# Moving the last item's softmax division out of the attention block and into the output projection of a two-layer transformer kernel

## The chip, the cores and the metric

The kernel runs as one program on one core of a Trainium2 chip. The metric is the device time of one execution in microseconds (us): the median of several executions. A profiled execution gives the span from its first to its last instruction, and the trace in which single instructions are read. TensorE (PE) does matrix products, VectorE (DVE), ScalarE (ACT) and GpSimd (POOL) do elementwise work, and SyncE (SP) issues the transfers (DMAs).

## The reference

Two transformer layers run one after the other over x of shape (2, 1024, 512): 2 batch entries, 1024 tokens, 512 features. Both have the same attention skeleton, with 16 heads of 32 features, a causal mask, and an output projection with a bias, a gate and a residual:

```python
w = jax.nn.softmax(scores, axis=-1)
oh = jnp.einsum('bhst,bhtd->bhsd', w, v)
...
o = oh.transpose(0, 2, 1, 3).reshape(Bx, Sx, Ex)
out = o @ Wo.T + bo
...
x = x + ga * _L0_attn_ref(h, ...)
h = _layernorm(x, axis=-1) * (1 + cb) + sb
```

Layer 0 has a latent attention and then a mixture of 8 experts, layer 1 a plain attention and then a gated feed-forward net with a Hadamard transform. The change touches both layers between the attention and the next layer norm, nowhere else.

## The kernel before

The program is a row of blocks. A block holds one instruction stream for each engine, and all five engines meet at its end before any goes on (the meeting shows in the trace as a branch at the block's own line, L697 for attention). The order within a stream is as written; semaphores carry the dependences between engines.

**Attention** (`attention`, from L659) works through `NI` = 8 items, 4 groups of features (four heads each) for each of the 2 batch entries; items 0 to 3 are batch entry 0, items 4 to 7 are entry 1. An item has two halves p (two heads each). For a half, PE computes scores twice (once for the row maxima, L832, once for the exponentials, L867), ACT takes the exponentials (L945), POOL masks the diagonal blocks (L758), and PE multiplies by the values (L857). The values carry a block of ones, so the same product also gives each row's sum: ACT stores both (`store`, L922) and SP's `result` (L708) sends the unnormalised outputs into `q_all` and the row sums into `k_all`.

**The division** of such an output (`share`, L1011) is done by DVE for one item and one half c of the columns (tokens c*512 to c*512+511) at a time: two reciprocals and two multiplications of 128x256. Then ACT rounds the quotient to the matmul format (`high_part`, L928, into `o_hi`) and POOL subtracts to get the remainder (`low_part`, L761, into `o_lo`). For items 0 to 5 both column halves, and for item 6 the first, are done within later items. What is left for the end of the block is the second half of item 6 and both halves of item 7 (L1049 to L1055). There too the projection's matrix Wo, loaded by `ld.load` (L1070), is split into `wo_hi` by ACT (L1079) and `wo_lo` by DVE (L1083). SP loads the residual x in four pieces of 1 MB (`load_x`, L1073) and then waits until the results have landed (L731).

**The projection** (`output_projection`, L1087) runs over `NT` = 16 groups n of 128 tokens: 0 to 7 are batch entry 0, 8 to 15 entry 1. A group is 12 matmuls (4 blocks of features times hi*hi, hi*lo, lo*hi) into one of 4 PSUM banks. After group 0 PE computes the bias through Wo into bank 4 (another 12 matmuls), to which DVE adds `bo` ("shift", L1136). For each group DVE adds the shift (L1142, "sum") and multiplies by the gate (L1144, "gate"), POOL adds the result to x (L1159, "add"), and DVE takes the statistics of the token group three before (L1148). SP loads `bo`, broadcast to 128 partitions, at the block's start, and then, in layer 1, W2 into the place of `k_all` (`load_w2`), in layer 0 expert weights.

In layer 0 a small block that clears semaphores (`renew`) lies between attention and projection, in layer 1 nothing.

Of the kernel before, what the change touches and what calls it, by code (L numbers as in the profile page):

```python
# [620 lines left out]
HP = 2  # L621
STEPS = [(c, tb) for c in range(NH) for tb in range(4 * c + 4)]
# [36 lines left out]
def attention(nc, ctx, t, sem, psum, q_all, k_all, v_all, stack_at, name, o_lo, o_hi, ld):  # L659
# [20 lines left out]
    s_res = [sem(f"{name}_res{p}") for p in range(2)]  # L680
    (s_seen, s_split, s_ve, s_init, s_s1, s_max, s_nm, s_mt, s_row, s_s2, s_exp, s_sel, s_pv, s_od, s_nch) = (sem(f"{name}_{n}") for n in (
         "seen", "split", "ve", "init", "s1", "max", "nm", "mt", "row", "s2", "exp", "sel", "pv", "od", "nch"))
    s_inv, s_div, s_ohi, s_olo = (sem(f"{name}_{n}") for n in ("inv", "div", "ohi", "olo"))
    NI = B * KC
    DMAS = 12
    CUT = 2
    PIECE = QC // CUT
# [9 lines left out]
    with nc.Block() as block:  # L697
        @block.sync
        def _(sp):
            def stack(i, p):  # L700
                sp.wait_ge(s_split, i * 6 + 6)
                for r, (x, y) in enumerate(((qh, kh), (qh, kl), (ql, kh))):
                    for part, to in ((x, qs[p]), (y, ks[p])):
                        for a in range(HP):
                            src = part[64 * p + HD * a:64 * p + HD * a + HD, :].bitcast(F32)
                            sp.dma_start(to[HD * r:HD * r + HD, a, :].bitcast(F32), src).then_inc(s_st[p], 16)

            def result(i, p):  # L708
# [24 lines left out]
        @block.gpsimd  # L733
        def _(pool):
# [25 lines left out]

            def low_part(i, c):  # L761
                pool.wait_ge(s_ohi, i * NH + c + 1)
                part = slice(c * QC, (c + 1) * QC)
                nc.gpsimd.tensor_tensor(o_lo[:, i, part], q_all[:, i, part], o_hi[:, i, part].bitcast(F32),
                                        ALU.subtract).then_inc(s_olo, 1)
# [13 lines left out]
            def body(i, first, last):  # L779
                for s in range(4):  # L780
                    select(i, 0, s)
                if not first:
                    pool.wait_ge(s_pv, item_base(i, 0, NSTEP))
                values(i, 1)
                if not last:
                    for q in range(2):
                        pool.wait_ge(s_st[q], i * (16 * DMAS) + 16 * DMAS)
                    high(i + 1)
                    for c in range(2):
                        low(i + 1, q_all, qh, ql, c)  # L790
                for s in range(8, NSTEP):
                    select(i, 0, s)
                    if not last and s < 10:
                        low(i + 1, k_all, kh, kl, s - 8)
                if i >= 2:
                    low_part(i - 2, 1)
                for s in range(4):
                    select(i, 1, s)
                if not last:
                    pool.wait_ge(s_pv, item_base(i, 1, NSTEP))  # L800
                    values(i + 1, 0)
                for s in range(8, NSTEP):
                    select(i, 1, s)
                if i >= 1:
                    low_part(i - 1, 0)
# [5 lines left out]
            low_part(NI - 2, 1)  # L811
            low_part(NI - 1, 0)
# [101 lines left out]
        def _(act):  # L914
# [13 lines left out]
            def high_part(i, c):  # L928
                act.wait_ge(s_div, (i * NH + c + 1) * CUT)
                part = slice(c * QC, (c + 1) * QC)  # L930
                nc.scalar.activation(o_hi[:, i, part], q_all[:, i, part], ACT.Copy).then_inc(s_ohi, 1)

            def item(i, p, prev, nxt):
                for s, (c, tb) in enumerate(STEPS):
                    at = max(0, tb * P - c * QC)
                    if s == 9 and p == 0 and i >= 2:
                        high_part(i - 2, 1)
                    if s == 9 and p == 1 and i >= 1:
                        high_part(i - 1, 0)
# [29 lines left out]
            ld.high(nc.scalar)  # L969
            high_part(NI - 2, 1)  # L970
            for c in range(NH):
                high_part(NI - 1, c)

        @block.vector
        def _(dve):
# [35 lines left out]
            def share(i, c):  # L1011
                for p in range(2):
                    dve.wait_ge(s_res[p], (i + 1) * 64)
                for u in range(CUT):
                    part = slice(c * QC + u * PIECE, c * QC + (u + 1) * PIECE)
                    nc.vector.reciprocal(k_all[:, i, part], k_all[:, i, part]).then_inc(s_inv, 1)  # L1016
                for u in range(CUT):
                    part = slice(c * QC + u * PIECE, c * QC + (u + 1) * PIECE)
                    dve.wait_ge(s_inv, (i * NH + c) * CUT + u + 1)
                    nc.vector.tensor_tensor(q_all[:, i, part], q_all[:, i, part], k_all[:, i, part],  # L1020
                                            ALU.mult).then_inc(s_div, 1)

# [11 lines left out]
            def body(i, last):  # L1034
                for it, nxt in (((i, 0), (i, 1)), ((i, 1), None if last else (i + 1, 0))):
                    maxima(*it, N_AHEAD, N_S1)
                    if it[1] == 0 and i >= 2:
                        share(i - 2, 1)
                    if it[1] == 1 and i >= 1:
                        share(i - 1, 0)  # L1040
# [12 lines left out]
            part = slice(QC, 2 * QC)  # L1053
            nc.vector.tensor_tensor(o_lo[:, NI - 1, part], q_all[:, NI - 1, part], o_hi[:, NI - 1, part].bitcast(F32),
                                    ALU.subtract).then_inc(s_olo, 1)  # L1055
# [3 lines left out]
class ProjectionLoads:  # L1059


    def __init__(self, t, name, layer, d_Wo, d_bo, x, x_src):
# [14 lines left out]
    def high(self, act):  # L1077
        act.wait_ge(self.s_w, 16)
        act.activation(self.wo_hi[:, :, :], self.wo[:, :, :], ACT.Copy).then_inc(self.s_whi, 1)  # L1079

    def low(self, dve):
        dve.wait_ge(self.s_whi, 1)
        dve.tensor_tensor(self.wo_lo[:, :, :], self.wo[:, :, :], self.wo_hi[:, :, :].bitcast(F32),  # L1083
                          ALU.subtract).then_inc(self.s_wlo, 1)


def output_projection(nc, ctx, t, sem, psum, o_lo, o_hi, ld, layer, name, prefetch=None, late=None, late_load=None):  # L1087
# [10 lines left out]
    with nc.Block() as block:  # L1098
        @block.sync
        def _(sp):  # L1100
            sp.dma_start(bo[:, :], ld.d_bo.rearrange("(o n) -> o n", o=1).broadcast_to([P, D])).then_inc(s_b, 16)
            if prefetch is not None:
                prefetch(sp)
# [6 lines left out]
        def _(pe):  # L1110
            for n in range(NT):
                b, q = divmod(n, QB)
                if n >= 4:
                    pe.wait_ge(s_sum, n - 3)
                for k in range(KC):
                    for r, (o, w) in enumerate(((o_hi, wo_hi), (o_hi, wo_lo), (o_lo, wo_hi))):
                        mm = nc.tensor.matmul(psum[n % 4][:, :], o[:, b * KC + k, q * P:(q + 1) * P], w[:, k, :],
# [11 lines left out]
        def _(dve):  # L1129
# [8 lines left out]
            for n in range(NT):  # L1138
                dve.wait_ge(s_ps, n + 1)
                if n >= TMPS:  # L1140
                    dve.wait_ge(s_add, n - TMPS + 1)
                nc.vector.tensor_tensor(tmp[n % TMPS][:, :], psum[n % 4][:, :], shift[:, :], ALU.add).then_inc(s_sum, 1)  # L1142
# [9 lines left out]

        @block.gpsimd
# [790 lines left out]
def build(nc, d, d_const, d_out):  # L1944
    ctx = ExitStack()
    with ctx:
# [9 lines left out]
        def sem(name):  # L1956
# [7 lines left out]
                     for n in ("w", "b", "whi", "wlo", *(f"x{g}" for g in range(NT // 4)))] for layer in range(2)]  # L1964
        psum = [ctx.enter_context(nc.psum_tensor(f"bank{i}", [P, QC], F32)) for i in range(8)]
# [85 lines left out]
        ld = ProjectionLoads(t, "op0", 0, d["L0_attn_Wo"], d["L0_attn_bo"], x, d_x)  # L2051
        o_lo, o_hi = at("o_lo_l0", [P, B * KC, S], FR, 32), at("o_hi_l0", [P, B * KC, S], FR, 96)
        attention(nc, ctx, t, sem, psum, q_all, k_all, v_all, 0, "at0", o_lo, o_hi, ld)
# [17 lines left out]
        ld = ProjectionLoads(t, "op1", 1, d["L1_attn_Wo"], d["L1_attn_bo"], x, d_res)  # L2071
        o_lo, o_hi = at("o_lo_l1", [P, B * KC, S], FR, 0), at("o_hi_l1", [P, B * KC, S], FR, 96)
        attention(nc, ctx, t, sem, psum, q_all, k_all, v_all, 32, "at1", o_lo, o_hi, ld)
# [71 lines left out]
```

## Time and profile before

| | us |
|---|---|
| median of 3 runs | 2260.11 (2253.68 to 2260.18) |
| profiled execution, its own time | 2254.91 |
| its span, first to last instruction | 2253.1 |
| PE busy | 1908.5 (85% of the span) |
| DVE busy | 1288.0 (57%) |
| ACT busy | 789.4 (35%) |
| POOL busy | 471.5 (21%) |

The mean granted clock of TensorE is 0.914 of full speed. PE is the engine with the most work, but a share of busy time says nothing of one place: around the projections one must look at the timeline. Busy time of an engine beside a busy PE costs nothing; an idle PE with nothing else that could fill it is time lost one to one. Layer 0's projection runs from 616.95 to about 669 us of the span, layer 1's from 1584.59 to about 1638 us.

### The profile page before, as it was taken

The page shows a single profiled execution, that of the slowest core. Times are in us where ns is not written, and L with a number is a line of the kernel's source. Part 1 is how long each engine was busy: PE and PEld are TensorE (multiplying, and loading weights), DVE is VectorE, ACT ScalarE, POOL GpSimd, SP SyncE. Part 2 cuts the span into 40 slices and gives each one's busy share as a digit, 9 for nine tenths or more (in the row PEclk, how much of TensorE's full clock was granted, in tenths as well). Part 3 has the DMA queues.
Part 4 walks back from the last instruction along what each step waited for, and adds up shares of the span by engine and source line. Part 5 has one row for each costly group of instructions (what it writes and reads, how often), then busy time and mean ns, then how long its engine had stood idle before and what let it go on. Part 6 is the DMA issues. An engine that isn't in the chain of part 4 may idle for free. (4 is left out here: it accounts for less than half of the span.)

```text
span 2253.1 us, 26102 instructions
## 1 busy us (share of the span) xinstructions
PE 1908.5 (85%) x8744; PEld 1330.1 (59%) x8744; DVE 1288.0 (57%) x2723; ACT 789.4 (35%) x1502; POOL 471.5 (21%) x622
## 2 busy tenths in 40 slices
PE   4586999999686899867979999997837999999996
PEld 1464555544364677636855455453716888888885
DVE  3456577777566444463335777776684444444443
ACT  0213555655405355403005655665014122211110
POOL 0000334333130333200002333332300111111111
PEclk7687999999897799988988999999868999999998
DMA  9002333434334466651022433434211000000001
GB/s 310 10 1 57 75 75 85 103 78 105 123 141 162 144 208 213 233 220 66 1 47 48 112 75 77 111 76 119 110 75 57 29 29 4 25 28 28 28 1 75
DMA packets 82028, 200.75 MB, mean 89 GB/s; under 512 B 26864, under 2 KB 27376, under 8 KB 79088
## 3 DMA queue, kind: packets, MB, share of 16 engines
q1 hardware_dynamic: 75664, 178.73, 26.7%
q0 software_dynamic: 6240, 20.45, 2.7%
q8 instruction: 67, 1.10, 0.2%
q14 instruction: 57, 0.47, 0.1%
HBM read 100.83 MB, written 31.20 MB: 59 GB/s over the span
## 5 line engine op out<-in xcount | busy, mean ns | idle before, releaser
L945 ACT ACTIVATE at_pt<-bank 128x512 f32<-128x512 f32 (+3 forms) x768 | 325.1, 495 | 242.2 <-PE bank L867 241.2
L985 DVE CUSTOM_DVE_ANT_0 bank<-bank,neg_row 128x128 f32<-128x128 f32 (+3 forms) x512 | 242.0, 512 | 164.5 <-PE bank L832 164.0
L832 PE MATMUL bank<-at_ks,at_qs 96*128 96x512 f32 (+3 forms) x768 | 268.1, 393 | 52.8 <-DMA at_ks<-at_kh 32.0
L857 PE MATMUL bank<-at_pt,at_ve 128*64 128x512 f32 (+3 forms) x1536 | 295.8, 507 | 0.0
L867 PE MATMUL bank<-at_qs,at_ks 128*128 128x512 f32 (+3 forms) x768 | 270.9, 393 | 28.3 <-ACT at_pt L945 25.7
L867 PEld LDWEIGHTS bank<-at_qs,at_ks 128*128 128x128 f32 x768 | 141.8, 195 | 173.1 <-issue 75.1
L758 POOL TENSOR_SCALAR_AFFINE_SELECT at_pt<-at_pt 128x256 f32<-128x256 f32 x256 | 104.0, 407 | 523.5 <-ACT at_pt L945 521.9
L832 PEld LDWEIGHTS bank<-at_ks,at_qs 96*128 96x128 f32 x768 | 150.7, 201 | 103.8 <-issue 32.6
L1726 PE MATMUL bank<-h_l1b_hi,ffn_whi 128*128 128x512 f32 x512 | 199.9, 391 | 9.8 <-DVE h_l1b_lo L1854 9.8
L1726 PE MATMUL bank<-h_l1b_hi,ffn_wlo 128*128 128x512 f32 x512 | 199.7, 390 | 0.0
L1726 PE MATMUL bank<-h_l1b_lo,ffn_whi 128*128 128x512 f32 x512 | 199.7, 390 | 0.0
L989 DVE TENSOR_REDUCE at_raw<-bank 128x1 f32<-128x512 f32 x256 | 167.4, 685 | 49.0 <-PE bank L832 45.8
L1866 POOL TENSOR_TENSOR ffn_hidlo<-ffn_hid,ffn_hidhi 128x512 fp32r<-128x512 f32 x64 | 82.6, 1290 | 513.1 <-ACT ffn_hidhi L1775 513.1
L857 PEld LDWEIGHTS bank<-at_pt,at_ve 128*64 128x64 f32 x1536 | 95.2, 139 | 128.1 <-issue 96.5
L1771 ACT ACTIVATE ffn_act<-bank 128x512 f32<-128x512 f32 x64 | 38.3, 598 | 368.2 <-PE bank L1726 368.2
L1808 DVE TENSOR_TENSOR ffn_hid<-ffn_act,bank 128x512 f32<-128x512 f32 x64 | 44.0, 687 | 205.6 <-ACT ffn_act L1771 205.5
L1726 PEld LDWEIGHTS bank<-h_l1b_hi,ffn_whi 128*128 128x128 f32 x512 | 96.5, 188 | 30.0 <-issue 10.0
L1726 PEld LDWEIGHTS bank<-h_l1b_lo,ffn_whi 128*128 128x128 f32 x512 | 96.5, 188 | 20.1
L1726 PEld LDWEIGHTS bank<-h_l1b_hi,ffn_wlo 128*128 128x128 f32 x512 | 96.4, 188 | 20.0
L1016 DVE RECIPROCAL k_l<-k_l 128x256 f32<-128x256 f32 x64 | 107.4, 1719 | 0.0
L1824 DVE TENSOR_TENSOR ffn_tmp<-bank,gate 128x512 f32<-128x512 f32 x128 | 79.5, 683 | 48.8 <-PE bank L1741 48.8
L1556 DVE TENSOR_TENSOR moe_wolo<-moe_wo,moe_wohi 128x1024 fp32r<-128x1024 f32 x39 | 47.8, 1225 | 95.0 <-ACT moe_wohi L1437 95.0
(321 smaller groups left out, 3454.1 us busy)
## 6 DMA issues: line engine op xcount, KB each, us to landing
moe_wo<-in_L_ffn_wo SPq DMA_DIRECT2D x39, 512.0 KB, 4.2
at_qs<-at_qh SPq DMA_DIRECT2D x128, 128.0 KB, 2.3
at_ks<-at_kh SPq DMA_DIRECT2D x128, 128.0 KB, 2.4
wmod_ring<-in_L_wmod SPq DMA_DIRECT2D x12, 1024.0 KB, 13.6
at_ks<-at_kl SPq DMA_DIRECT2D x64, 128.0 KB, 2.4
at_qs<-at_ql SPq DMA_DIRECT2D x64, 128.0 KB, 2.4
k_l<-at_res SPq DMA_DIRECT2D x64, 128.0 KB, 2.4
moe_wi<-in_L_ffn_wi SPq DMA_DIRECT2D x8, 1024.0 KB, 9.2
```

What stands on the lines that cost most here:

```text
L758: nc.gpsimd.affine_select(here, here, pattern=[[0, HP], [1, P]], compare_op=ALU.is_ge, fill=0.0, base=0, channel_multiplier=-1).then_inc(s ...
L832: nc.tensor.matmul(bank(n, u)[:, 0:cols], qs[n % 2][0:3 * HD, a, q * P:(q + 1) * P], ks[n % 2][0:3 * HD, a, c * QC:c * QC + cols], start=T ...
L857: mm = nc.tensor.matmul(POD[c][64 * a:64 * a + 64, at:QC], ve[p][:, tb, a, :], pt[s % PTS][:, a, at:QC], start=(tb == 0), stop=(tb == 4 * ...
L867: nc.tensor.matmul(PS2[u % 3][:, at:QC], ks[p][:, a, tb * P:(tb + 1) * P], qs[p][:, a, c * QC + at:(c + 1) * QC], start=True, stop=True).t ...
L945: nc.scalar.activation(pt[s % PTS][:, a, at:QC], PS2[u % 3][:, at:QC], ACT.Exp).then_inc(s_exp, 1)
L985: nc.vector.tensor_tensor_reduce(out=here, in0=here, in1=t.neg_row[:, QC - n:QC], scale=-1.0, scalar=3e38, op0=ALU.add, op1=ALU.min, accum ...
L989: nc.vector.tensor_reduce(raw[:, p, u:u + 1], here, AX.X, ALU.max, negate=True).then_inc(s_max, 1)
L1016: nc.vector.reciprocal(k_all[:, i, part], k_all[:, i, part]).then_inc(s_inv, 1)
L1556: tt(wo_lo[j % 3][:, :, :].rearrange("p c d -> p (c d)"), wo_raw[j % 3][:, :], wo_hi[j % 3][:, :, :].rearrange("p c d -> p (c d)").bitcast ...
L1726: mm = nc.tensor.matmul(bank[c][:, :], w[:, k, col], z[:, T, k, :], start=(k == 0 and r == 0), stop=(k == KC - 1 and r == 2))
L1824: nc.vector.tensor_tensor(tmp[:, sub, :], ACC[sub][:, :], t.gate[:, layer, 1, T // NH, :], ALU.mult).then_inc(s_tmp, 1)
L1866: nc.gpsimd.tensor_tensor(hid_lo[c][:, :], hid[c][:, :], hid_hi[c][:, :].bitcast(F32), ALU.subtract).then_inc(s_lo, 1)
```

## The change

The end of the attention block loses the division of item 7, and all rounding that follows from it. Of the division of item 6's second half DVE's part stays in attention; its `high_part` and `low_part` go to the start of the projection. Wo's split moves from the end of the block into DVE's stream, right after the last `share` within the items, and DVE now does both steps. In the projection, DVE divides item 7 (`ld.share`) before groups 1 and 3, ACT and POOL follow, POOL's `low_part` standing before its adds of groups 3 and 5. PE starts with batch entry 0, which needs items 0 to 3 alone, and waits for the last items' parts before groups 8 and 12. It has seven banks in place of four. SP no longer waits for the results at the end of attention; in the projection it waits for the whole division before it loads W2 or the experts into `k_all`'s place. The pieces of `ProjectionLoads` are the former local functions, moved into a class with semaphores that outlive the block.

```diff
@@ attention, SP
             sp.wait_ge(s_s2, NI * 2 * N_S2)
             ld.load_x(sp)
-            for p in range(2):
-                sp.wait_ge(s_res[p], NI * 4 * 16)
@@ attention, POOL, end
             body(NI - 1, False, True)
-            low_part(NI - 2, 1)
-            low_part(NI - 1, 0)
@@ attention, ACT, end
             store(NI - 1, 1, 1)
-            ld.high(nc.scalar)
-            high_part(NI - 2, 1)
-            for c in range(NH):
-                high_part(NI - 1, c)
@@ attention, DVE, end
             body(NI - 1, True)
-            ld.low(nc.vector)
-            share(NI - 2, 1)
-            share(NI - 1, 0)
-            share(NI - 1, 1)
-            dve.wait_ge(s_ohi, NI * NH)
...
+            ld.split(nc.vector)
+            ld.share(nc.vector, NI - 2, 1)
@@ ProjectionLoads
+    def split(self, dve):
+        dve.wait_ge(self.s_w, 16)
+        dve.tensor_copy(self.wo_hi[:, :, :], self.wo[:, :, :]).then_inc(self.s_whi, 1)
         dve.wait_ge(self.s_whi, 1)
         dve.tensor_tensor(self.wo_lo[:, :, :], self.wo[:, :, :], self.wo_hi[:, :, :].bitcast(F32),
                           ALU.subtract).then_inc(self.s_wlo, 1)
...
@@ output_projection
-    vbb_hi, vbb_lo = (t.at(f"{name}_vbb_{n}", [P, KC, P], FR, 172 + 2 * i) for i, n in enumerate(("hi", "lo")))
+    vbb_hi, vbb_lo = (t.at(f"{name}_vbb_{n}", [P, KC, P], FR, 146 + 2 * i) for i, n in enumerate(("hi", "lo")))
     TMPS = 4
+    RING = psum[0:4] + psum[5:8]
@@ SP
             sp.dma_start(bo[:, :], ld.d_bo.rearrange("(o n) -> o n", o=1).broadcast_to([P, D])).then_inc(s_b, 16)
+            sp.wait_ge(ld.s_div, NI * NH * CUT)
             if prefetch is not None:
@@ PE
-                if n >= 4:
-                    pe.wait_ge(s_sum, n - 3)
+                if n == 0:
+                    pe.wait_ge(ld.s_wlo, 1)
+                    pe.wait_ge(ld.s_olo, (NI - 1) * NH - 1)
+                if b == B - 1 and q % 4 == 0:
+                    pe.wait_ge(ld.s_olo, (NI - 1) * NH + q // 4 + 1)
+                if n >= len(RING):
+                    pe.wait_ge(s_sum, n - len(RING) + 1)
@@ DVE
             for n in range(NT):
+                if n in (1, 3):
+                    ld.share(nc.vector, NI - 1, n // 2)
                 dve.wait_ge(s_ps, n + 1)
@@ ACT
+            ld.high_part(nc.scalar, NI - 2, 1)
+            for c in range(NH):
+                ld.high_part(nc.scalar, NI - 1, c)
@@ POOL
+            ld.low_part(nc.gpsimd, NI - 2, 1)
             for n in range(NT):
+                if n in (3, 5):
+                    ld.low_part(nc.gpsimd, NI - 1, n // 5)
```

DVE's stream before, layer 1, from the last division within the items (`k_l` is `k_all`, the row sums; `q_l` is `q_all`) through the end of attention (L697) to the projection's first gate:

```order
L1016 RECIPROCAL k_l_12905<-k_l_12905 128x256 x2
L1020 TENSOR_TENSOR q_l_12904<-q_l_12904,k_l_12905 128x256 x2
L1083 TENSOR_TENSOR op_wo_lo<-op_wo,op_wo_hi 128x2048
...
L1054 TENSOR_TENSOR o_lo_l_13682<-q_l_12904,o_hi_l_13683 128x512
L697 UNCONDITIONAL_BRANCH
...
L1136 TENSOR_TENSOR op_shift<-bank,op_bo 128x512
L1142 TENSOR_TENSOR op_tmp_19303<-bank,op_shift 128x512
L1144 TENSOR_TENSOR op_tmp_19303<-op_tmp_19303,gate 128x512
```

Three divisions stand where the first "..." is. The same stream now, to the first group with statistics:

```order
L1057 TENSOR_TENSOR q_l_12907<-q_l_12907,k_l_12908 128x256 x2
L1043 CAST op_wo_hi<-op_wo 128x2048
L1045 TENSOR_TENSOR op_wo_lo<-op_wo,op_wo_hi 128x2048
L1053 RECIPROCAL k_l_12908<-k_l_12908 128x256 x2
L1057 TENSOR_TENSOR q_l_12907<-q_l_12907,k_l_12908 128x256 x2
L696 UNCONDITIONAL_BRANCH
...
L1139 TENSOR_TENSOR op_tmp_19276<-op_tmp_19276,gate 128x512
L1053 RECIPROCAL k_l_12908<-k_l_12908 128x256 x2
L1057 TENSOR_TENSOR q_l_12907<-q_l_12907,k_l_12908 128x256 x2
L1136 TENSOR_TENSOR op_tmp_19277<-bank,op_shift 128x512
```

One division and the split of Wo stand ahead of the block's end, and two divisions stand between the projection's groups (the second before group 3). POOL's stream in layer 1's projection, now, from the block's start to the add of group 5:

```order
L696 UNCONDITIONAL_BRANCH
L1154 UNCONDITIONAL_BRANCH
L1068 TENSOR_TENSOR o_lo_l_13681<-q_l_12907,o_hi_l_13682 128x512
L1163 TENSOR_TENSOR x_l1b<-x_l1b,op_tmp_19276 128x512
L1163 TENSOR_TENSOR x_l1b<-x_l1b,op_tmp_19277 128x512
L1163 TENSOR_TENSOR x_l1b<-x_l1b,op_tmp_19278 128x512
L1068 TENSOR_TENSOR o_lo_l_13681<-q_l_12907,o_hi_l_13682 128x512
L1163 TENSOR_TENSOR x_l1b<-x_l1b,op_tmp_19279 128x512
L1163 TENSOR_TENSOR x_l1b<-x_l1b,op_tmp_19276 128x512
L1068 TENSOR_TENSOR o_lo_l_13681<-q_l_12907,o_hi_l_13682 128x512
L1163 TENSOR_TENSOR x_l1b<-x_l1b,op_tmp_19277 128x512
```

Before, its last remainders stood ahead of L697 and only the 16 adds behind it. Three remainders (L1068) now stand in front of or between adds.

## Rows read from the trace of the kernel before

**Rows 1.** Waits, 1560 to 1640 us: engine, instruction, releaser: total, times, longest

```profile
PE bank L1117 <- PEq L697: 18.1, 1, 18.1
...
SPq L697 <- PEq L697: 12.4, 1, 12.4
```

**Rows 2.** Timeline, layer 1, end of attention: start, duration, engine, line, [idle before]

```profile
1564.11 2.37 PE L857 MATMUL bank<-at_pt,at_ve 128*64 128x512 f32 x16
...
1567.15 1.14 SPq L713 DMA_DIRECT2D q_l<-at_res  x2
...
1568.95 2.29 DVE L1083 TENSOR_TENSOR op_wo_lo<-op_wo,op_wo_hi 128x2048 fp32r<-128x2048 f32 x1 [14.14 <-ACT op_wo_hi L1079]
1569.61 2.17 SPq L1075 DMA_DIRECT2D x_l1b<-x_mid  x4
1571.16 3.35 DVE L1016 RECIPROCAL k_l<-k_l 128x256 f32<-128x256 f32 x2
1574.44 0.69 DVE L1020 TENSOR_TENSOR q_l<-q_l,k_l 128x256 f32<-128x256 f32 x2
...
1583.58 0.69 DVE L1054 TENSOR_TENSOR o_lo_l<-q_l,o_hi_l 128x512 fp32r<-128x512 f32 x1 [0.70 <-ACT o_hi_l L931]
1584.55 0.33 SPq L1101 DMA_DIRECT2D op_bo<-in_L_attn_bo  x1
...
1584.59 0.77 PE L1117 MATMUL bank<-op_wo_hi,o_hi_l 128*128 128x512 f32 x1 [18.11 <-PEq L697]
...
1593.05 0.69 DVE L1136 TENSOR_TENSOR op_shift<-bank,op_bo 128x512 f32<-128x512 f32 x1 [7.30 <-PE bank L1124]
```

**Rows 3.** Timelines of PE, SP and DVE, layer 0, the same place

```profile
596.03 2.37 PE L857 MATMUL bank<-at_pt,at_ve 128*64 128x512 f32 x16
...
601.53 2.82 SPq L1075 DMA_DIRECT2D x_l0b<-in_L_attn_x  x4
...
615.51 0.69 DVE L1054 TENSOR_TENSOR o_lo_l<-h_l0a,o_hi_l 128x512 fp32r<-128x512 f32 x1 [0.69 <-ACT o_hi_l L931]
...
616.95 0.76 PE L1117 MATMUL bank<-op_wo_hi,o_hi_l 128*128 128x512 f32 x1 [18.54 <-PEq L2023]
...
624.58 0.69 DVE L1136 TENSOR_TENSOR op_shift<-bank,op_bo 128x512 f32<-128x512 f32 x1 [6.48 <-PE bank L1124]
...
665.38 0.69 DVE L1142 TENSOR_TENSOR op_tmp<-bank,op_shift 128x512 f32<-128x512 f32 x1 [0.70 <-PE bank L1117]
```

**Rows 4.** Timelines of DVE and POOL, layer 1, the projection's last groups

```profile
1631.13 0.69 DVE L1142 TENSOR_TENSOR op_tmp<-bank,op_shift 128x512 f32<-128x512 f32 x1 [0.70 <-PE bank L1117]
...
1633.85 0.69 DVE L1142 TENSOR_TENSOR op_tmp<-bank,op_shift 128x512 f32<-128x512 f32 x1 [0.70 <-PE bank L1117]
1634.57 0.69 DVE L1144 TENSOR_TENSOR op_tmp<-op_tmp,gate 128x512 f32<-128x512 f32 x1
1635.18 0.69 DVE L1148 BATCH_NORM_STATS2 norm_stats<-x_l1b 128x6 f32<-128x512 f32 x1
...
1632.62 1.29 POOL L1159 TENSOR_TENSOR x_l1b<-x_l1b,op_tmp 128x512 f32<-128x512 f32 x1 [1.43 <-DVE op_tmp L1144]
```

**Rows 5.** Stretches: busy PE, PEld, DVE, ACT, POOL (count), PEclk, DMA share, GB/s

```profile
614.00:615.00 1.00, 0.00 (x0) 0.00 (x0) 0.81 (x3) 0.15 (x1) 0.00 (x0) 0.50 0.45 174
...
1581.00:1581.50 0.50, 0.00 (x0) 0.00 (x0) 0.50 (x1) 0.00 (x0) 0.01 (x1) 0.50 0.44 180
```

**Rows 6.** Layer 1, issue to landing of x (L1075), `bo` (L1101), W2 (L2078)

```profile
DMA to landing us min/median/max: 4.9/7.7/10.7
...
DMA to landing us min/median/max: 5.2/5.2/5.2
...
DMA to landing us min/median/max: 7.3/10.4/13.3
```

**Rows 7.** Timelines of DVE and POOL: a division beside POOL's casts, layer 1

```profile
1293.58 2.23 DVE L1020 TENSOR_TENSOR q_l<-q_l,k_l 128x256 f32<-128x256 f32 x2
...
1293.31 1.04 POOL L742 CAST at_qh<-q_l 128x1024 fp32r<-128x1024 f32 x1 [0.92 <-issue]
```

More of the change, by code:

```diff
@@ L621 @@
 HP = 2
+NI = B * KC
+CUT = 2
+PIECE = QC // CUT
 STEPS = [(c, tb) for c in range(NH) for tb in range(4 * c + 4)]
@@ L679, in attention @@
     s_st = [sem(f"{name}_stack{p}") for p in range(2)]
-    s_res = [sem(f"{name}_res{p}") for p in range(2)]
+    s_res, s_inv, s_div, s_ohi, s_olo = ld.s_res, ld.s_inv, ld.s_div, ld.s_ohi, ld.s_olo
     (s_seen, s_split, s_ve, s_init, s_s1, s_max, s_nm, s_mt, s_row, s_s2, s_exp, s_sel, s_pv, s_od, s_nch) = (sem(f"{name}_{n}") for n in (
          "seen", "split", "ve", "init", "s1", "max", "nm", "mt", "row", "s2", "exp", "sel", "pv", "od", "nch"))
-    s_inv, s_div, s_ohi, s_olo = (sem(f"{name}_{n}") for n in ("inv", "div", "ohi", "olo"))
-    NI = B * KC
     DMAS = 12
-    CUT = 2
-    PIECE = QC // CUT
     ORDER = ring_order(2 * NI - 1)
@@ L759, in select @@
                                         base=0, channel_multiplier=-1).then_inc(s_sel, 1)
[L761 to L765, printed above, removed]
             def values(i, p):
@@ L1009, in parts @@
                 nc.vector.tensor_tensor(lo, m, hi, ALU.subtract).then_inc(s_nm, 1)
[L1011 to L1021, printed above, removed]
             dve.wait_ge(s_split, 2)
@@ L1037, in body @@
                     if it[1] == 0 and i >= 2:
-                        share(i - 2, 1)
+                        ld.share(nc.vector, i - 2, 1)
                     if it[1] == 1 and i >= 1:
-                        share(i - 1, 0)
+                        ld.share(nc.vector, i - 1, 0)
                     if nxt is not None:
@@ L1047, in _, with __init__ @@
             body(NI - 1, True)
-            ld.low(nc.vector)
-            share(NI - 2, 1)
-            share(NI - 1, 0)
-            share(NI - 1, 1)
-            dve.wait_ge(s_ohi, NI * NH)
-            part = slice(QC, 2 * QC)
-            nc.vector.tensor_tensor(o_lo[:, NI - 1, part], q_all[:, NI - 1, part], o_hi[:, NI - 1, part].bitcast(F32),
-                                    ALU.subtract).then_inc(s_olo, 1)
+            ld.split(nc.vector)
+            ld.share(nc.vector, NI - 2, 1)
 class ProjectionLoads:
-    def __init__(self, t, name, layer, d_Wo, d_bo, x, x_src):
+    def __init__(self, t, name, layer, d_Wo, d_bo, x, x_src, o, o_lo, o_hi, den):
+        self.o, self.o_lo, self.o_hi, self.den = o, o_lo, o_hi, den
+        self.s_inv, self.s_div, self.s_ohi, self.s_olo, *self.s_res = t.s_share[layer]
         self.wo = t.at(f"{name}_wo", [P, KC, D], F32, 128)
@@ L1084, in low, with share, high_part, low_part @@
                           ALU.subtract).then_inc(self.s_wlo, 1)
+    def share(self, dve, i, c):
+        for p in range(2):
+            dve.wait_ge(self.s_res[p], (i + 1) * 64)
+        for u in range(CUT):
+            part = slice(c * QC + u * PIECE, c * QC + (u + 1) * PIECE)
+            dve.reciprocal(self.den[:, i, part], self.den[:, i, part]).then_inc(self.s_inv, 1)
+        for u in range(CUT):
+            part = slice(c * QC + u * PIECE, c * QC + (u + 1) * PIECE)
+            dve.wait_ge(self.s_inv, (i * NH + c) * CUT + u + 1)
+            dve.tensor_tensor(self.o[:, i, part], self.o[:, i, part], self.den[:, i, part],
+                              ALU.mult).then_inc(self.s_div, 1)
+    def high_part(self, act, i, c):
+        act.wait_ge(self.s_div, (i * NH + c + 1) * CUT)
+        part = slice(c * QC, (c + 1) * QC)
+        act.activation(self.o_hi[:, i, part], self.o[:, i, part], ACT.Copy).then_inc(self.s_ohi, 1)
+    def low_part(self, pool, i, c):
+        pool.wait_ge(self.s_ohi, i * NH + c + 1)
+        part = slice(c * QC, (c + 1) * QC)
+        pool.tensor_tensor(self.o_lo[:, i, part], self.o[:, i, part], self.o_hi[:, i, part].bitcast(F32),
+                           ALU.subtract).then_inc(self.s_olo, 1)
 def output_projection(nc, ctx, t, sem, psum, o_lo, o_hi, ld, layer, name, prefetch=None, late=None, late_load=None):
@@ L1141, in _ @@
                     dve.wait_ge(s_add, n - TMPS + 1)
-                nc.vector.tensor_tensor(tmp[n % TMPS][:, :], psum[n % 4][:, :], shift[:, :], ALU.add).then_inc(s_sum, 1)
+                nc.vector.tensor_tensor(tmp[n % TMPS][:, :], RING[n % len(RING)][:, :], shift[:, :],
+                                        ALU.add).then_inc(s_sum, 1)
                 dve.wait_ge(s_sum, n + 1)
@@ L1151, in _ @@
                 nc.vector.bn_stats(t.stats[:, n, :], x[:, n, :]).then_inc(s_stats, 1)
+        @block.scalar
+        def _(act):
+            ld.high_part(nc.scalar, NI - 2, 1)
+            for c in range(NH):
+                ld.high_part(nc.scalar, NI - 1, c)
         @block.gpsimd
         def _(pool):
+            ld.low_part(nc.gpsimd, NI - 2, 1)
             for n in range(NT):
+                if n in (3, 5):
+                    ld.low_part(nc.gpsimd, NI - 1, n // 5)
                 if n % 4 == 0:
@@ L1964, in build @@
                      for n in ("w", "b", "whi", "wlo", *(f"x{g}" for g in range(NT // 4)))] for layer in range(2)]
+        t.s_share = [[ctx.enter_context(nc.semaphore(f"share{layer}_{n}"))
+                      for n in ("inv", "div", "ohi", "olo", "res0", "res1")] for layer in range(2)]
         psum = [ctx.enter_context(nc.psum_tensor(f"bank{i}", [P, QC], F32)) for i in range(8)]
```

22 lines of the change are left out of this document (7 added, 15 removed).

## The prediction

> **What bounds the kernel now.** I read the list of waits around each projection first, then the timeline of the same stretch, then the DMA share by short stretches. The waits [rows 1] show PE's longest idle stretch of this part: 18.1 us before its first projection matmul, ended by the block's end at L697; SP had waited 12.4 us for the same thing. The timeline [rows 2] shows what fills it. PE's last product of attention ends at 1564.11 + 2.37 = 1566.48. SP issues the last results at 1567.15 and the four loads of x until 1569.61 + 2.17 = 1571.78, its last issue in the block. DVE, idle for 14.14 us until ACT has rounded Wo, then subtracts (2.29), divides three times, and finishes the last remainder at 1583.58 + 0.69 = 1584.27. PE starts at 1584.59, so the meeting costs 0.32. Layer 0 [rows 3] has the same picture: PE stops at 598.40, SP has issued all at 604.35, DVE ends at 616.20 and PE starts at 616.95, 0.75 later, since the clearing block lies between.
>
> In the projection PE is the bound: groups come 2.72 us apart (1631.13 to 1633.85 in [rows 4]), and DVE waits 0.70 for PE in each. DVE's own work in a group is sum, gate and statistics, starting 0.72 and 0.61 apart, and the next sum could start some 0.7 later: 2.03 us. Thus DVE has 0.7 us to spare in a group, some 10 us in all. That reserve decides this change.
>
> **The end of attention.** What is removed from behind PE's last product: Wo's rounding and subtraction, three divisions and the last rounding, all from 1567 to 1584. What remains is SP's stream. In layer 1 the block can end at 1571.78 + 0.32 = 1572.10 in place of 1584.59: 12.49 earlier. In layer 0 at 604.35 + 0.75 = 605.10 in place of 616.95: 11.85. Together 24.3 us, the most the change can give by this route.
>
> **Wo's split and item 6 within the last item.** DVE gets a copy of 128x2048, the subtraction (2.29) and one division (3.28 from its first reciprocal to the multiplication, 0.6 more to the next instruction: 3.9) [rows 2]. A DVE copy of this shape isn't in the trace; it lies between nothing and the subtraction of the same shape, 2.29, and I take that. 8.5 us go into the 14.14 that DVE was idle, so they end about 3 us ahead of PE's last product. Cost 0; it would take over 5.6 us more to cost anything. ACT loses its 1.9 us rounding, and the two items' roundings go beside the projection where ACT has nothing else: 0.
>
> **PE's clock.** At 1581 the granted clock is 0.50, the 1.2 GHz level, after an idle PE [rows 5]. The first 24 matmuls of the projection end with the shift's start: 1593.05 - 1584.59 = 8.46 us in layer 1 and 624.58 - 616.95 = 7.63 in layer 0 [rows 2, 3], where two groups at the full level take 5.44. The idle stretch shrinks from 18.1 to 5.6 us (6.7 in layer 0). Whether the clock falls in so short a stretch these rows don't show: the cost is between 0 and the same 3.0 and 2.2 us. I keep the same, as the nearest rows are of a PE idle for this reason, so this term gives 0.
>
> **The bias load.** It is now issued 0.3 us behind the loads of x, not 12.8 us behind them. The pieces of x land 4.9 to 10.7 us after issue, those of W2 7.3 to 13.3 [rows 6]: about 2.5 us for each MB, one after another. The engines' share falls to 0.44 within 1581.00 to 1581.50, and to 0.45 within 614 to 615 [rows 5], so the last bytes of x move at about 1581.2 and 614.45. `bo` then comes after them. Alone it took 5.2 us from issue to landing. So in layer 1 it lands between 1582.5 (0.6 us for its 256 KB at the rate of x, and the 0.7 that the last x needed to land) and 1587.1 (the last x at 1581.9 and the full 5.2 behind it). I take 1584.7, the middle, and likewise 618.0 for layer 0 (615.8 to 620.4). PE's bias product would be ready at 1572.10 + 8.46 = 1580.6 and 605.10 + 7.63 = 612.7, so the load, not PE, starts DVE's shift: 4.1 and 5.3 us late.
>
> The Trainium skill, DMA: Bandwidth & Descriptors, Queues, rings and completion order, says that on each DMA engine descriptors are consumed in ring order. The landings of x and W2 agree. If instead the bias overtook x, the shift would start with PE's product, and the sum would be the first rival's below.
>
> **DVE and POOL in the projection.** From the start of the shift to the sum of group 15 DVE now has:
> - shift, sum and gate of group 0: 0.72 + 0.72 + 0.61 = 2.05;
> - the first division: 3.9;
> - groups 1 and 2, without statistics: 2.7, and 0.7 for gate 2, which meets POOL's add of group 1 (1.29 [rows 4], started 0.7 earlier): 3.4;
> - the second division: 3.9;
> - 12 groups of 2.05, from the sum of group 3 to that of group 15: 24.6;
> - once 1.3, where POOL's second remainder pushes the adds one behind and a gate meets them.
>
> The sum is 39.15. The two meetings rest on [rows 7]: two multiplications beside POOL's cast took 2.23 us, and without POOL 0.69 [rows 2]. A gate or multiplication reads two tiles from SBUF, as those did. If they didn't hold each other up at all the chain would be 37.2, if each of some 12 further gates lost 0.1 it would be 40.4. I take 39.15.
>
> The Trainium skill, SBUF — State Buffer, Who interferes with whom, has this as a rule: a VectorE instruction with two SBUF inputs and a GpSimd instruction that reads SBUF exclude each other for a whole instruction, the later one waiting. The trace agrees with it by the 2.23 against 0.69. Without the rule the sum would be 37.2 in each layer.
>
> The last sum then starts at 1584.7 + 39.15 = 1623.85 against 1633.85 before: 10.0 earlier. PE alone would allow 1633.85 - 12.49 = 1621.36, so DVE is the bound by 2.5 us. Layer 0: 618.0 + 39.15 = 657.15 against 665.38 [rows 3], 8.2 earlier; PE would allow 653.5. After the last sum the tail is as before.
>
> **PE's new waits and the banks.** Group 8 needs item 7's first remainder. It stands in POOL's stream behind the add of group 2: 2.05 + 3.9 + 3.4 + 0.7 to the end of gate 2, 1.3 for the add, 1.3 for the remainder, 12.7 us behind the shift: 1597.4 and 630.7. PE comes to group 8 7 x 2.72 = 19.0 us after its bias product, at 1599.6 and 631.8. It doesn't wait, with 2.2 and 1.1 us to spare. Group 12 is 10.9 us later and its remainder some 8. Seven banks let PE run up to 7 groups ahead of DVE's sums; with four it would first wait at group 7, which it reaches 16.3 us after its bias product, at 1596.9, for the sum of group 3, over 1584.7 + 2.05 + 3.9 + 3.4 + 3.9 + 0.7 = 1598.65. The three added banks spare PE 1.8 us there, and nothing at the end, which DVE sets.
>
> **The held loads.** SP sends W2 after the second division, about 1584.7 + 13.3 = 1598.0 instead of 1584.9; the last lands 13.3 us later with its issues, 1613. The first to need it is the next block, at about 1628. The experts' first four in layer 0 come at 631.3 and are over by 647, ahead of the others, which wait for PE's last group at about 653. Cost 0; a landing 15 us later would be needed.
>
> **The sum.** 10.0 + 8.2 = 18.2 us. The profiled execution took 2254.91 us, 1.8 over its span: 2236.7 after. The median of the runs shown is 5.2 above that execution (two of three runs at 2260), which gives 2241.9. I forecast the middle, 2239.
>
> **Rivals.**
> - *PE stays the bound, 20%.* The bias lands early and POOL delays nothing: the shift starts at 1582.5, the chain takes 37.2, the last sum could start at 1619.7, ahead of PE's. The gain is 24.3: 2230.6 to 2235.8. For it: the bounds permit it. Against: both must be at the favourable end, in layer 0 as well, where 615.8 + 37.2 = 653.0 is only 0.5 ahead of PE.
> - *The chain is longer, 14%.* The bias takes its full 5.2 behind x (2.4 us later in each layer) and each meeting costs more, 1.2 us in a layer. The gain is 18.2 - 7.2 = 11: 2244 to 2249. For it: x and `bo` share the engines, and POOL's stream holds three more instructions. Against: 5.2 contains a start-up that lies beside x.
> - *Slower: the clock stays low, 3%.* If the granted clock stayed at 0.50 in a projection, a group would take 5.44 instead of 2.72; beyond 24.3 / 2.72 = 9 such groups in all the change loses. With one projection at the low level from its third group on, 14 x 2.72 = 38 us are lost and some 24 won: about 2269. For it: PE still starts at the low level. Against: in both layers the 24th matmul is over after 8.46 and 7.63 us, the full level came within the first group or two, and PE's stream remains as dense.
> - *The block's end doesn't move, 3%.* Another engine or the meeting itself holds it, as if the divisions still stood there: 2255 to 2260, no change.
>
> The forecast itself has 60%. What a measurement of this kernel can tell from no change is 0.3%, 6.8 us. All but the last two cases lie beyond it: faster 94%, same 3%, slower 3%. The range takes in the first two rivals: 2230 to 2249.
>
> **What would show it.** In the profile after: PE's idle stretch before the projections 5.6 and 6.7 us instead of 18.1 and 18.5; the shift released by the DMA of `bo`, at about 12.6 us after PE's start, not by PE; DVE without waits for PE in the projection's middle; gates longer than 0.69 next to adds; no wait of PE at groups 8 and 12; DVE's split of Wo over before 1560. The forecast is wrong if the bias lands with the first x, if PE waits for `o_lo`, or if DVE's last sum comes less than 0.8 us behind the last group of PE.

## The result, and the profile after

| | before | changed | |
|---|---|---|---|
| median us | 2251.36 (6 runs) | 2231.55 (6 runs, 2226.64 to 2236.07) | ratio 0.9904 [0.9875, 0.9934] |
| profiled execution us | 2254.91 | 2229.80 | -25.1 |
| measured twice more | 2251.62; 2252.46 | 2231.26; 2231.89 | 0.9913 [0.9891, 0.9934]; 0.9919 [0.9897, 0.9941] |

The change makes the kernel about 20 us faster. The 6 runs of before include the 3 shown ahead of the prediction; the later ones are shorter (2245.5 to 2249.1), so the median that the forecast of 2239 leaned on was some 9 us high. The ratio that I forecast, 2239 to 2260.11, is 0.9907. That it nearly meets the measured one is luck: the sum under it is 18.2 us, the rest of the 21.1 came from averaging two values of the kernel before, and the traces show 23.3. The likeliest case also named the wrong engine as the last one.

The waits of the changed kernel around layer 1's projection, 1555 to 1630 us (total, times, longest):

```profile
DVE op_shift L1128 <- DMA op_bo<-in_L_attn_bo: 9.3, 1, 9.3
...
PE bank L1109 <- PEq L696: 6.0, 1, 6.0
...
DVE op_tmp L1136 <- PE bank L1109: 1.3, 2, 0.7
```

PE's idle stretch of 18.1 us [rows 1] is now 6.0. ("PEq" is PE's sequencer, at the branch that ends the block.) The shift is released by the bias load, as forecast. The third line is the one that the forecast denies: DVE waits for PE again, twice, where it should have been late to the end. The timelines of SP, PE and DVE in layer 1, against [rows 2, 4]:

```profile
1555.62 1.23 SPq L712 DMA_DIRECT2D k_l<-at_res  x2
1556.90 2.25 SPq L1039 DMA_DIRECT2D x_l1b<-x_mid  x4
1559.55 0.33 SPq L1087 DMA_DIRECT2D op_bo<-in_L_attn_bo  x1
...
1559.74 0.76 PE L1109 MATMUL bank<-op_wo_hi,o_hi_l 128*128 128x512 f32 x1 [5.97 <-PEq L696]
...
1570.02 0.69 DVE L1128 TENSOR_TENSOR op_shift<-bank,op_bo 128x512 f32<-128x512 f32 x1 [9.28 <-DMA op_bo<-in_L_attn_bo]
...
1572.08 3.36 DVE L1053 RECIPROCAL k_l<-k_l 128x256 f32<-128x256 f32 x2
1575.36 0.69 DVE L1057 TENSOR_TENSOR q_l<-q_l,k_l 128x256 f32<-128x256 f32 x2
...
1578.01 1.28 DVE L1139 TENSOR_TENSOR op_tmp<-op_tmp,gate 128x512 f32<-128x512 f32 x1
...
1601.56 0.67 DVE L1136 TENSOR_TENSOR op_tmp<-bank,op_shift 128x512 f32<-128x512 f32 x1
...
1603.48 0.67 DVE L1136 TENSOR_TENSOR op_tmp<-bank,op_shift 128x512 f32<-128x512 f32 x1
...
1606.15 0.69 DVE L1136 TENSOR_TENSOR op_tmp<-bank,op_shift 128x512 f32<-128x512 f32 x1 [0.61 <-PE bank L1109]
...
1608.87 0.69 DVE L1136 TENSOR_TENSOR op_tmp<-bank,op_shift 128x512 f32<-128x512 f32 x1 [0.70 <-PE bank L1109]
```

SP's last issue of the block ends at 1559.15 and PE starts 0.6 later. The shift starts 10.28 us after PE, not 12.6. Two sums that follow each other without a wait are 1.92 apart (1601.56 to 1603.48; they are those of groups 12 and 13).

Times from issue to landing in layer 1, of the four pieces of x and of the bias:

```profile
DMA to landing us min/median/max: 5.0/7.8/10.8
...
DMA to landing us min/median/max: 10.4/10.4/10.4
```

The last piece of x is issued at 1558.5 and lands at about 1569.3, the bias at 1559.55 + 10.4 = 1569.95, some 0.65 behind it. In layer 0 PE starts at 604.01, the shift at 614.82 (10.81 later), the sum of group 14 at 650.58 and the last at 653.12:

```profile
604.01 0.77 PE L1109 MATMUL bank<-op_wo_hi,o_hi_l 128*128 128x512 f32 x1 [6.84 <-PEq L2029]
```

```profile
614.82 0.69 DVE L1128 TENSOR_TENSOR op_shift<-bank,op_bo 128x512 f32<-128x512 f32 x1 [9.84 <-DMA op_bo<-in_L_attn_bo]
...
650.58 0.67 DVE L1136 TENSOR_TENSOR op_tmp<-bank,op_shift 128x512 f32<-128x512 f32 x1
...
653.12 0.69 DVE L1136 TENSOR_TENSOR op_tmp<-bank,op_shift 128x512 f32<-128x512 f32 x1 [0.55 <-PE bank L1109]
```

The rest of the program varies by some us between executions, so I compare one part of it, called the stretch below: from the end of PE's last attention product to the start of the last sum. In layer 1 before it is 1633.85 - 1566.48 = 67.37. After, PE's product ended at 1559.74 - 5.97 = 1553.77, and the stretch is 55.10.

| us | layer 0 | layer 1 | both, against before |
|---|---|---|---|
| before | 66.98 | 67.37 | |
| changed (three profiles) | 55.96, 56.03, 55.64 | 55.10, 55.09, 55.14 | -23.3, -23.2, -23.6 |
| bias first | 56.58 | 54.25 | -23.5 |
| four banks | 56.11 | 54.99 | -23.3 |
| two reciprocals more | 57.78 | 57.41 | -19.2 |
| split at the end | 56.32 | 54.92 | -23.1 |
| split alone | 62.90 | 62.44 | -9.0 |
| x late | 53.31 | 52.09 | -29.0 |
| results and x late | 48.10 | 47.66 | -38.6 |

The three profiles are those of the result and of the two repetitions. The stretches give 23.3 us and the medians 19.8 to 20.6; the intervals of the three ratios reach 23 to 28 us. The two agree within what is measured, no closer.

### The profile page after: what moved, and what is told of

Read it like the earlier page. It is cut to its first block and busy times, and to the rows that moved or that the text cites. A ratio compares the mean times of both kernels' runs of the same rounds, so it can differ in the third digit from the quotient of the medians.

```text
span 2228.1 us, 26104 instructions
## 1 busy us (share of the span) xinstructions
PE 1906.7 (86%) x8744; PEld 1328.6 (60%) x8744; DVE 1295.3 (58%) x2723; ACT 785.9 (35%) x1500; POOL 476.2 (21%) x624
```

## The experiments

All ratios are to runs of the kernel before on the same chip. The changed kernel was measured again beside six of the experiments; its times and stretches stand in the tables above and are as expected. The other three (x late, and the two that were executed once) have only the kernel before beside them, so against the changed kernel they are compared by their stretches.

> The changed kernel once more, as the measure for the three others of this call. 23 us in the two projections' stretches of its trace: 0.990 of the kernel before, PE's last group ending the projection, DVE waiting for PE again from about group 14 on.

> The changed kernel again, as the measure for the three others of this call: 0.990 of the kernel before.

**The bias ahead of x.** SP issues the bias load before those of x, and no longer in the projection.

```diff
             sp.wait_ge(s_s2, NI * 2 * N_S2)
+            ld.load_b(sp)
             ld.load_x(sp)
...
@@ output_projection, SP
-            sp.dma_start(bo[:, :], ld.d_bo.rearrange("(o n) -> o n", o=1).broadcast_to([P, D])).then_inc(s_b, 16)
```

> The bias row is loaded ahead of the residual x instead of behind it (issued in the attention block, after the last results). Theory P (the projection's end is set by PE, DVE has caught up): the shift starts with PE's bias product, some 8.3 us after PE's start instead of 10.3 to 10.8, DVE waits for PE from about group 12 on, the time is within 1 us of the changed kernel (0.3 us later per layer at most, for one more issue ahead of the block's end). Theory D (my forecast: DVE's chain sets the end): each layer ends as much earlier as the shift starts earlier, 2.0 and 2.5 us, 4.5 in all.

2233.20 us, 0.9916 [0.9899, 0.9934], beside the changed kernel's 0.9913. DVE in layer 1:

```profile
1570.28 0.69 DVE L1131 TENSOR_TENSOR op_shift<-bank,op_bo 128x512 f32<-128x512 f32 x1 [6.08 <-PE bank L1119]
...
1600.19 0.69 DVE L1139 TENSOR_TENSOR op_tmp<-bank,op_shift 128x512 f32<-128x512 f32 x1 [0.21 <-PE bank L1112]
```

The shift now follows PE's product, 8.5 us after PE's start in layer 0 and 7.1 in layer 1, and DVE waits for PE from group 11 on, 5 times in each layer. It has what it lacked by my forecast, and the end is where it was: the two stretches together are 0.2 us shorter than the changed kernel's, where theory D asks for 4.5. Theory P holds, theory D falls. Taken singly they differ by +0.7 and -0.9. PE idles 0.3 and 0.4 us longer, for the one more issue ahead of the block's end, and the rest is the clock: the 24 first matmuls, from the start of the first to that of the 25th, took 8.30 and 6.88 us, against means of 7.86 and 8.13.

**Four banks.**

```diff
-    RING = psum[0:4] + psum[5:8]
+    RING = psum[0:4]
```

> The projection's ring is four banks again instead of seven, all else as in the changed kernel. Theory P: with four banks PE waits at group 7 for the sum of group 3 by 0 to 0.5 us, and nowhere else, so the three banks are worth under 0.5 us per layer: no change that can be measured. Rival (the banks carry the gain, since DVE stands still for two divisions while PE runs): PE waits at groups 5 to 8 by 2 us or more in each layer, 4 us or more slower than the changed kernel.

2232.12 us, 0.9916 [0.9898, 0.9934]. One wait of PE for a sum appears, before group 7 of layer 0; in layer 1 none:

```profile
PE bank L1109 <- DVE op_tmp L1136: 0.3, 1, 0.3
```

The three banks carry nothing of the gain beyond those 0.3 us.

**Two reciprocals more on DVE.**

```diff
...
+                if n == 2:
+                    for u in range(2):
+                        nc.vector.reciprocal(extra[:, u, :], t.gate[:, layer, 0, 0, 0:PIECE])
```

> DVE does two more reciprocals of 128x256 (3.3 us, of other data, into a tile that nobody reads) between groups 1 and 2 of each projection. Theory P with the slack that the trace of the changed kernel shows (DVE's last sum could have started 1.5 us earlier in layer 1 and 0.6 in layer 0): each layer ends 1.8 and 2.7 us later, 4.5 in all. If DVE set the end already: 6.6 in all. If DVE had 3 us or more to spare in each layer: 0.

2239.62 us, 0.9943 [0.9924, 0.9961]. The stretches are 1.9 and 2.3 us longer than the changed kernel's means, 4.2 in all for 6.6 added, and no sum waits for PE any more, not even the last of layer 1:

```profile
1617.67 0.67 DVE L1140 TENSOR_TENSOR op_tmp<-bank,op_shift 128x512 f32<-128x512 f32 x1
```

(In layer 1 the shift came 11.36 us after PE's start here, 1.1 later than in the changed kernel.) What didn't come through is the reserve: 1.4 us in layer 0, and 1.0 + 1.1 in layer 1. Theory P was right, with very little to spare. This rests on the traces alone: the medians differ by 8.4, which lies nearer to the 6.6 of theory D, and their intervals can't tell the two apart. More than 4.2 is not in these stretches, and I have no cause for the rest.

**Wo's split alone, in the kernel before.**

```diff
@@ attention, ACT, end
-            ld.high(nc.scalar)
...
@@ attention, DVE, end
-            ld.low(nc.vector)
+            ld.split(nc.vector)
             share(NI - 2, 1)
...
```

> The kernel before with one part of the change: Wo is split by DVE within the last item; all divisions and roundings stay at the end of attention, four banks. Theory: 4.2 us of the split and 3.9 of item 6's division leave the path, but the next division must wait until the last results have landed, about 5.4 us after PE's last product, not 8.5 as now: each layer 3.2 us shorter, 6.4 in all. Rival (each removed instruction counts in full): 8 us per layer, 16 in all.

2247.87 us (12 runs), 0.9979 [0.9963, 0.9995]: 4.6 us, at most 8.3 by the interval. The stretches of its one profile are 4.1 and 4.9 us shorter, 9.0 in all, somewhat more than that; I had expected 6.4. DVE in layer 1:

```profile
1563.20 0.86 DVE L1019 TENSOR_TENSOR q_l<-q_l,k_l 128x256 f32<-128x256 f32 x2
1573.15 3.36 DVE L1015 RECIPROCAL k_l<-k_l 128x256 f32<-128x256 f32 x2 [9.09 <-DMA k_l<-at_res]
```

What replaces the split as the limit is the landing of the last results, 5 us after PE's last product (which ends at 1568.22 here). PE's idle stretches are 3.6 us shorter in each layer, the rest is the clock (the shift starts 7.2 us after PE in both, against 7.63 and 8.46 before). Both removed steps together are 8.1 us, so most of them only uncovers the wait for the results. While the divisions still stand at the end, moving the split gives 9.0 of the change's 23.3 us by the traces, 1.7 of it by the clock.

**The split back at the end, in the changed kernel.**

```diff
-            ld.split(nc.vector)
             ld.share(nc.vector, NI - 2, 1)
+            ld.low(nc.vector)
...
             store(NI - 1, 1, 1)
+            ld.high(nc.scalar)
```

> The changed kernel with Wo's split put back to the end of the attention block: ACT rounds it after its last store, DVE subtracts. Theory: both are over 4.7 us after PE's last product, while SP issues until 5.2 us after it, so the split was hidden behind SP anyway: no change. Rival (moving the split is what lets the block end early): 4.2 us per layer, 8 us slower than the changed kernel.

2230.66 us, 0.9920 [0.9893, 0.9946], beside 0.9919. Timelines of DVE and SP in layer 1:

```profile
1552.07 2.29 DVE L1048 TENSOR_TENSOR op_wo_lo<-op_wo,op_wo_hi 128x2048 fp32r<-128x2048 f32 x1 [10.25 <-ACT op_wo_hi L1044]
```

```profile
1552.72 2.32 SPq L1040 DMA_DIRECT2D x_l1b<-x_mid  x4
```

The split ends at 1554.36, SP's last issue at 1555.04. Once the divisions are gone the split is hidden behind SP, wherever it stands. So the part of the change that carries the gain is the moved division, with its rounding. The wait for the results, which SP dropped as well, can't carry any of it: in the changed kernel they land 2.2 to 2.4 us after their issue, the last at about 1558.7 and 602.0, before SP's last issue ends (1559.15 and 602.96). No run moved the division alone.

In layer 1 of this run the bias landed 11.6 us after its issue, the shift started 11.51 us after PE, and no sum waited for PE. The margin between the two engines is that small.

**x late.** SP's `load_x` moves behind the bias load in the projection.

> The changed kernel with SP's four issues of x moved into the projection, behind the bias row; the last results stay in the attention block. PE's idle stretch is then between those of the changed kernel (6.0 and 6.8 us) and of the one with late results (1.1 and 1.5): 3.8 and 4.6. It asks which of the two parts of that kernel's gain is the clock. If the granted clock falls in such a stretch too, the first 24 matmuls take about 8.3 us as in the changed kernel and the gain on it is 2.2 + 2.2 = 4.4 us; if it stays, they take 5.8 and the gain is some 9.5.

2226.00 us, 0.9884 [0.9858, 0.9910]. PE idles for 4.34 us in layer 0 and 3.92 in layer 1. PE's first matmuls in layer 0, then in layer 1 (start, duration):

```profile
603.33 0.77 PE L1109 MATMUL bank<-op_wo_hi,o_hi_l 128*128 128x512 f32 x1 [4.34 <-PEq L2029]
603.89 0.63 PE L1109 MATMUL bank<-op_wo_lo,o_hi_l 128*128 128x512 f32 x1
604.32 0.63 PE L1109 MATMUL bank<-op_wo_hi,o_lo_l 128*128 128x512 f32 x1
```

```profile
1555.94 0.47 PE L1109 MATMUL bank<-op_wo_hi,o_hi_l 128*128 128x512 f32 x1 [3.92 <-PEq L696]
1556.24 0.40 PE L1109 MATMUL bank<-op_wo_lo,o_hi_l 128*128 128x512 f32 x1
...
1557.39 0.63 PE L1109 MATMUL bank<-op_wo_hi,o_hi_l 128*128 128x512 f32 x1
1557.81 0.63 PE L1109 MATMUL bank<-op_wo_lo,o_hi_l 128*128 128x512 f32 x1
...
1561.03 0.39 PE L1116 MATMUL bank<-op_wo_hi,op_vbb_hi 128*128 128x512 f32 x1
```

In layer 0 they run at the 1.2 GHz level from the start, 0.43 apart (granted clock 0.50 from 603.3 to 608.4). In layer 1 the first run at the full clock, 0.23 apart; then the clock falls with PE busy (0.42 apart, granted clock 0.50 from 1557.4 to 1560.8), and the last of the bias product run at the full level again. The shift starts 8.17 and 7.36 us after PE. The first answer was right, with 5.6 us on the changed kernel instead of 4.4.

**Results and x late.** The last half item's results go behind the bias load as well; this is also the version that beats both kernels.

```diff
@@ attention, SP
-            for p in range(2):
-                result(NI - 1, p)
-            sp.wait_ge(s_s2, NI * 2 * N_S2)
-            ld.load_x(sp)
+            result(NI - 1, 0)
...
@@ output_projection, SP
             sp.dma_start(bo[:, :], ld.d_bo.rearrange("(o n) -> o n", o=1).broadcast_to([P, D])).then_inc(s_b, 16)
+            ld.load_last(sp)
+            ld.load_x(sp)
```

> The changed kernel with SP's issues of the last half item's results and of x moved from the attention block's end to the projection's start, behind the bias row. The block then ends with ACT's last store. PE's idle stretch before the projections shrinks from 6.0 and 6.8 us to about 1.3 and 1.8. Theory: PE starts 4.5 us earlier in each layer. If the granted clock stays at 1.0 over so short a stretch, the first 24 matmuls also take 5.5 us instead of 8.3: together some 14 us less than the changed kernel, less what DVE then lacks. If the clock falls all the same: 9 us. Rival: the results' landing (5 us after the block's start) and the bias row hold up DVE, whose chain of 37.3 us from the shift then sets the end: no earlier than 5.3 + 37.3 = 42.6 us after PE's start, against PE's own 46.4, so it costs nothing.

2220.23 us (5 runs), 0.9857 [0.9829, 0.9884]: 11.7 us below the changed kernel's 2231.89, measured beside it. PE and DVE in layer 1:

```profile
1553.33 0.47 PE L1116 MATMUL bank<-op_wo_hi,o_hi_l 128*128 128x512 f32 x1 [1.10 <-PEq L696]
```

```profile
1559.09 0.69 DVE L1135 TENSOR_TENSOR op_shift<-bank,op_bo 128x512 f32<-128x512 f32 x1 [4.76 <-PE bank L1123]
...
1599.89 0.69 DVE L1143 TENSOR_TENSOR op_tmp<-bank,op_shift 128x512 f32<-128x512 f32 x1 [0.70 <-PE bank L1116]
```

PE idles for 1.1 us (1.54 in layer 0), and the shift, which follows its 24 first matmuls, starts 5.76 us after PE: the clock stayed at the full level, 2.4 GHz (granted clock 1.00 from 1553.3 to 1559.0). The last sum comes 46.56 us after PE's start, PE's own time. DVE waits in groups 11 to 15. The theory holds; the traces give 15.2 us on the changed kernel, 10.4 by PE's earlier start and 4.9 by the clock.

**The same with two reciprocals more.**

> The kernel with late results, and two more reciprocals (3.3 us) on DVE between groups 1 and 2. In the changed kernel these cost 1.7 to 2.3 us in each layer. Here DVE waits for PE in groups 11 to 15, five times some 0.7: it has about 3.9 us to spare. Theory: the last sum comes 46.6 us after PE's start as without them, to 0.3 us, and DVE waits in the last group or two alone. If DVE had no more to spare than in the changed kernel: 2 us later in each layer.

Executed once, 2214.17 us. The last sum comes 46.53 and 46.54 us after PE's start, and DVE waits once in each layer, in group 15. As expected: here the 3.3 us cost nothing.

**POOL without item 7's second remainder.**

> POOL doesn't compute item 7's second remainder; ACT writes a copy of the quotient in its place (the remainder's subtraction is left out). It asks whether the gate of group 6, which took 1.72 us in both layers of the changed kernel against 0.69 for others, was held up by that POOL instruction. Theory (POOL and DVE exclude each other where both read two tiles of SBUF): gate 6 takes 0.69 to 0.76, and DVE catches up with PE one group earlier in each layer; the first projection's last sum comes no earlier than PE allows, so the stage is as long as before within 0.7 us. Rival (the 1.72 is something in the gate itself, a bank or a semaphore): it stays.

Executed once, 2229.12 us. The subtraction for item 7's second half is left out; ACT writes a copy of the quotient in its place. Layer 1: gates of groups 5 and 6 in the changed kernel, then POOL's instructions beside them, then the same gates without the remainder, and the add beside gate 5:

```profile
1587.65 0.75 DVE L1139 TENSOR_TENSOR op_tmp<-op_tmp,gate 128x512 f32<-128x512 f32 x1
...
1589.63 1.72 DVE L1139 TENSOR_TENSOR op_tmp<-op_tmp,gate 128x512 f32<-128x512 f32 x1
```

```profile
1587.81 1.74 POOL L1068 TENSOR_TENSOR o_lo_l<-q_l,o_hi_l 128x512 fp32r<-128x512 f32 x1
1589.50 1.29 POOL L1163 TENSOR_TENSOR x_l1b<-x_l1b,op_tmp 128x512 f32<-128x512 f32 x1
```

```profile
1586.94 1.05 DVE L1139 TENSOR_TENSOR op_tmp<-op_tmp,gate 128x512 f32<-128x512 f32 x1
...
1589.22 0.69 DVE L1139 TENSOR_TENSOR op_tmp<-op_tmp,gate 128x512 f32<-128x512 f32 x1
```

```profile
1586.15 1.29 POOL L1165 TENSOR_TENSOR x_l1b<-x_l1b,op_tmp 128x512 f32<-128x512 f32 x1 [0.99 <-DVE op_tmp L1139]
```

Gate 6 starts 0.13 behind the add and ends 0.56 behind it, with its own 0.69 after the add's 1.29; the remainder, starting 0.16 behind gate 5, took 1.74 instead of 1.27. Without the remainder gate 6 takes 0.69 in both layers. Gate 5 of layer 1 now takes 1.05: it met an add that started 0.79 ahead of it, and ends 0.55 behind that add. The delay follows POOL's instruction, not the gate. DVE first waits for PE in group 13 in both layers, one group earlier in layer 1 and two in layer 0; the stretches are 55.73 and 55.17, unchanged.

## Why the prediction was right or wrong

- *The end of attention, 12.49 us earlier in layer 1 and 11.85 in layer 0.* Right. PE idles for 5.97 and 6.84 instead of 18.11 and 18.54: 12.1 and 11.7. The 0.5 us that lack are mostly the meeting, 0.59 and 1.05 us behind SP's last issue where I had 0.32 and 0.75.
- *Wo's split and item 6 cost nothing.* Right. The copy that I priced at 2.29 takes 1.23, and the three steps end 4 us ahead of PE's last product. With the split back at the end, the time is the same.
- *The clock term 0.* Right to 1 us. From the first matmul to the start of the 25th it takes 8.13 us in layer 1 and 8.12 in layer 0, against 8.26 and 7.43 before (the 8.46 and 7.63 that I read run to the shift's start, 0.2 later): 0.6 us lost. The 23.8 us of less idleness (12.1 + 11.7) less these 0.6 are the stretches' 23.3 to 0.1. The run with idle stretches of 1.1 and 1.5 us shows what shorter ones would have given: 5.56 us, 2.6 less in each layer.
- *The bias load.* The mechanism is right: it lands behind x, 10.4 us after its issue instead of 5.2, and releases the shift. Its size is wrong. I put it 12.6 and 12.9 us behind PE's start, the middle of the bounds; it was 10.28 and 10.81, at the favourable end, since it landed only 0.65 us behind the last piece of x. In other runs of the same order of loads the shift came up to 11.5 us behind PE.
- *DVE's chain of 39.15 us.* This step failed. From the shift to the sum of group 13 it took 1603.48 - 1570.02 = 33.5; two steps of 1.92 more make 37.3, the value that I had given as the bound without meetings. That the two values are the same is partly chance, for the meetings exist: gate 2 took 1.28 and gate 6 1.72, which is 0.6 and 1.0 us over a gate of 0.69, where I had 0.7 and 1.3. What I mis-sized is the step: it is 1.92, not 2.05, and 12 of them are 1.6 us. I had added 0.7 for an instruction's tail where the next starts 0.61 behind. In layer 0 the chain was 650.58 - 614.82 + 1.92 = 37.7.
- *DVE sets the end, by 2.5 us and more.* Wrong, and it follows from the two: 10.28 + 37.3 = 47.6 us after PE's start is 1.5 ahead of PE's own 49.13. In layer 0 10.81 + 37.7 = 48.5 is 0.6 ahead of 49.11. My own sign of a wrong forecast, a last sum that comes right behind PE's last group, is what the trace shows. The right case was the first rival, to which I gave 20%: PE the bound, 24.3 us less what the first matmuls lose. Its condition that POOL delays nothing was not needed. The bias load ahead of x, which changed nothing, shows it from one side, the two reciprocals, of which 4.2 of 6.6 us came through in the traces, from the other.
- *PE's new waits, banks, held loads cost nothing.* Right, as far as shown. PE waits for no remainder, and four banks do as well, with one wait of 0.3 us where I had put 1.8. For the held loads no run was made; in the changed kernel's trace DVE, the first to read W2, waits for no load, and the wait for the experts is 0.8 us as before.

## What to carry to other kernels

After work has been taken off the path, look at the issuing engine next: here SP's last eight issues made up most of the 6 to 7 us for which PE still idled, and moving them gained over half as much again. Where a helper engine is to catch up with the bound one, sum its start-to-start steps and not its durations: 0.13 us over 12 steps plus 2 us of a load decided which engine was last. When two engines are within 1 to 2 us of each other, as here, a forecast should say so rather than name one. The bias load behind 4 MB on the same queue landed just after them. Issuing it first started the shift 2 to 3 us earlier and gained nothing, since DVE was not the last engine: such a move pays only where the waiting engine sets the end.

## What the runs showed of the hardware that I had not expected

The granted clock can fall after PE has resumed: in layer 1 of "x late", with 3.92 us of idleness, the first six matmuls ran at the full level, 2.4 GHz, the next eight at 1.2 GHz, the others at the full one. In layer 0 of the same run, with 4.34 us, it was low from the first matmul. With 1.1 and 1.5 us of idleness it didn't fall.

A gate and a POOL instruction that overlap delay each other, in both directions: POOL's remainder grew from 1.27 to 1.74 us behind a gate, and the gate from 0.69 to 1.72 behind POOL. The Trainium skill, SBUF — State Buffer, Who interferes with whom, says that the later of two such instructions blocks until the first has ended; the trace agrees, with gate 6 ending 0.56 us after the add that it met.
